# A fused eight-core transformer kernel: first output projection ahead of the fourth-order product, matrix-series steps one expert later, series sums inside the first normalisation

**Trace summary.** The page is one execution under the profiler, slowest core; times in us unless marked ns, Lnnn a source line. Parts: engine busy times, 40 slices in busy tenths (PEclk is TensorE's granted clock), DMA queues, the critical chain, the costliest instruction groups (busy, mean ns, idle before and its releaser), DMA issues.

```text
span 125.9 us, 2849 instructions; the slowest of 8 cores (124.8 to 125.9 us)
## 1 busy us (share of the span) xinstructions
PE 116.3 (92%) x1087; PEld 102.5 (81%) x1087; DVE 71.8 (57%) x258; ACT 60.3 (48%) x179; POOL 25.7 (20%) x52
## 2 busy tenths in 40 slices
PE   6969997999999999999999989969989899999992
PEld 6856896899998789787799956757978877899991
DVE  0236447724566688553479884959864876341241
ACT  4021751576346899892057361640600344387550
POOL 3135953456002000100770004001000103000000
PEclk9999999999999999959999999999999999999999
DMA  2899999999999994000000000000000000000000
GB/s 44 137 285 298 318 293 309 356 278 308 351 330 317 303 337 172 10 5 0 0 5 0 3 0 3 5 0 0 5 0 0 0 0 0 5 0 3 0 0 23
DMA packets 3472, 14.18 MB, mean 113 GB/s; under 512 B 385, under 2 KB 1154, under 8 KB 2818
## 3 DMA queue, kind: packets, MB, share of 16 engines
q1 hardware_dynamic: 3458, 14.00, 35.1%
HBM read 13.93 MB, written 0.07 MB: 111 GB/s over the span
## 4 chain that ended last, share of the span: by engine, by line
PE 65%; DVE 16%; ACT 7%; issue 4%; DMA 4%; POOL 1%; SPq 1%; POOLq 0%; DVEq 0%
PE bank L1487 15%; PE bank L1504 11%; PE bank L1273 6%; ACT hs L534 5%; DMA params<-params_in 4%; PE bank L1414 4%; PE bank L1400 4%; PE bank L1248 3%; PE bank L1240 2%; DVE rinv L835 2%; PE bank L1212 1%; PE bank L1260 1%; PE bank L1324 1%; PE bank L1378 1%; PE bank L1207 1%
## 5 line engine op out<-in xcount | busy, mean ns | idle before, releaser
L1400 PE MATMUL bank<-ones 128*128 128x128 f32 x168 | 24.5, 295 | 1.0 <-POOL ones L384 1.0
L1400 PEld LDWEIGHTS bank<-ones 128*128 128x128 f32 x168 | 22.8, 211 | 1.1 <-POOL ones L384 1.0
L1487 PE MATMUL bank<-xnT,moe 128*128 128x128 f32 x160 | 21.8, 278 | 0.3 <-DVE xnT L745 0.3
L1487 PEld LDWEIGHTS bank<-xnT,moe 128*128 128x128 f32 x160 | 19.5, 192 | 0.7 <-DVE xnT L745 0.7
L631 ACT ACTIVATE hs<-bank,moe 128x128 f32<-128x128 f32 x48 | 13.9, 367 | 8.4 <-PE bank L1487 8.4
L1504 PE MATMUL bank<-moe,hs 128*128 128x128 f32 x120 | 16.6, 277 | 0.3 <-DVE hs L1020 0.3
L1504 PEld LDWEIGHTS bank<-moe,hs 128*128 128x128 f32 x120 | 14.8, 192 | 0.7 <-DVE acc L976 0.4
L378 POOL TENSOR_TENSOR rstd<-veps,neghalf 128x1 f32<-128x1 f32 x7 | 3.9, 554 | 43.1 <-DVE veps L732 43.1
L976 DVE SCALAR_TENSOR_TENSOR acc<-bank,wgt,acc 128x128 f32<-128x128 f32 x16 | 5.6, 349 | 10.2 <-PE bank L1504 10.1
L488 ACT ACTIVATE early<-bank 128x384 f32<-128x384 f32 (+1 forms) x9 | 4.2, 467 | 5.6 <-PE bank L1414 2.5
L1414 PE MATMUL bank<-early 128*128 128x128 f32 x48 | 6.7, 283 | 0.0
(11 more groups left out here) (312 smaller groups left out, 218.7 us busy)
## 6 DMA issues: line engine op xcount, KB each, us to landing
moe<-moe_in SPq DMA_DIRECT2D x4, 1028.0 KB, 21.6
moe<-moe_in SPq DMA_DIRECT2D x4, 768.0 KB, 22.4
moe<-moe_in SPq DMA_DIRECT2D x4, 514.0 KB, 13.0
params<-params_in SPq DMA_DIRECT2D x1, 1100.0 KB, 27.5
params<-params_in SPq DMA_DIRECT2D x1, 802.0 KB, 9.7
params<-params_in SPq DMA_DIRECT2D x1, 768.0 KB, 26.1
params<-params_in SPq DMA_DIRECT2D x1, 455.0 KB, 7.2
early<-gens_in SPq DMA_DIRECT2D x1, 384.0 KB, 5.7
```

The source lines that it names most:

```text
L1400: mm(bank[ps][:, 0:128], ones[:], ones[:], start=True, stop=True)
L1487: last = mm(up_at(m, e)[:, cols], expert(m, e)[:, cols], xnT[:, n], start=True, stop=True)
```

**Starting point.**

| | before |
|---|---|
| time, median of 3 runs (lowest to highest) | 127.77 us (127.54 to 127.99) |
| the profiled execution's own time | 127.94 us |
| its span, slowest core | 125.9 us |
| spans of the eight cores | 124.8 to 125.9 us |
| PE busy | 116.3 us (92%) |
| DVE busy | 71.8 us (57%) |
| ACT busy | 60.3 us (48%) |
| POOL busy | 25.7 us (20%) |

**Computes.**

```python
x = x + _L0_xattn_ref(_layernorm(x), ctx_1024, ctx_1024, ...)   # softmax attention, out @ out_w.T + out_b
# first feed-forward
xn = (x - mu) * rsqrt(var + EPS) * ln_gamma + ln_beta
abel_out = gelu(xn @ abel_w + abel_b)
logits = xn @ moe_gate_w + moe_gate_b
topw, topi = top_k(logits, 2)
w_dense = sum(one_hot(topi, 8) * softmax(topw)[..., None], axis=-2)
h = gelu(einsum('bsd,edh->ebsh', xn, ew1) + eb1)
eo = einsum('ebsh,ehd->ebsd', h, ew2) + eb2
moe_out = einsum('ebsd,bse->bsd', eo, w_dense)
for i in range(3):
    moe_out = moe_out @ expm(gens[i])
gate = sigmoid(concatenate([abel_out, moe_out]) @ gc_w + gc_b)
x = x + abel_out * (1 - gate) + moe_out * gate
```

**Change tried.** In the first attention TensorE issues the output projection ahead of the two halves of the fourth-order product, and signals each half by itself. On VectorE the two sums behind it are parted: `series_high` stands in the layer normalisation behind the copy of x, `series_mid` behind the normalised values. The eighth-order product stands behind the transposition of the normalised values and the keys and values of the second attention. `series_sum` stands behind the scaling of the transposed values. The transposition of the sum and the first squaring go into turns 0 and 1 of the expert loop, and each later squaring, turning and rotation step goes one turn later, on TensorE, ScalarE and VectorE. The counters `up_ps`, `h_ready` and `down_ps` become one semaphore each for all three feed-forwards, with waits of `E * m + ...` in place of one semaphore for each; those hunks are left out below.

```diff
--- before.py
+++ after.py
...
@@ -630,15 +629,18 @@
                         for c in range(CHUNKS[m]):
                             last = nc.scalar.activation(hs[:, e % RING, 128 * c:128 * (c + 1)], src[:, 128 * c:128 * (c + 1)],
                                                         ACT.Gelu, bias=expert(m, e)[:, bias_at + c:bias_at + c + 1])
-                        last.then_inc(h_ready[m], 1)
+                        last.then_inc(h_ready, 1)
                     if m == 0 and e == 0:
-                        squared_half(0, 0)
-                        squared_half(0, 1).then_inc(sq_ready, 1)
+                        act.wait_ge(pw_turned, 1)
+                        copy(pw[:, 1], bank[7][:, 0:384].rearrange("p (g n) -> p g n", g=3)).then_inc(pw_ready, 1)
                         act.wait_ge(abel_ps, 1)
                         nc.scalar.activation(abel[:, 0], bank[5][:, 0:128], ACT.Gelu).then_inc(abel_ready, 1)
                     if m == 0 and e == 1:
+                        squared_half(0, 0)
+                        squared_half(0, 1).then_inc(sq_ready, 1)
+                    if m == 0 and e == 2:
                         squared_half(1, 0).then_inc(turn_ready, 1)
-                    if m == 0 and e == 2:
+                    if m == 0 and e == 3:
                         squared_half(1, 1).then_inc(sq_ready, 1)
                     if m and e == 0:
                         router()
@@ -687,8 +689,6 @@
             act.preload_act_table(ACT.Exp)
             attention(0)
             keys_values(1, 2)
-            act.wait_ge(pw_turned, 1)
-            copy(pw[:, 1], bank[7][:, 0:384].rearrange("p (g n) -> p g n", g=3)).then_inc(pw_ready, 1)
             experts(0)
             act.wait_ge(v3_ps, 1)
             copy(V3, bank[7][:]).then_inc(v3_ready, 1)
@@ -734,6 +734,7 @@
 
                     nc.vector.tensor_scalar(veps[:, 8:9], mv[:, 1, 1:2], EPS, None, ALU.add).then_inc(mv_ready, 1)
                     residual(0)
+                    series_high()
                 if n in (2, 3, 4, 5, 7):
 
                     nc.vector.tensor_scalar(xn[:, n], src, mv[:, n, 0:1], None, ALU.subtract).then_inc(xn_ready, 1)
@@ -748,6 +749,8 @@
                 dve.wait_ge(rstd_ready, n + 1 if n < 6 else n)
                 nc.vector.tensor_scalar(xn[:, n], src, mv[:, n, 0:1], rstd[:, n:n + 1], ALU.subtract,
                                         ALU.mult).then_inc(xn_ready, 1)
+                if n == 1:
+                    series_mid()
 
             def series_fourth():
                 dve.wait_ge(gens_loaded, 16)
@@ -755,17 +758,20 @@
                 nc.vector.scalar_tensor_tensor(flat(lift), flat(gen), X1 / (X2 * SCALED), flat(gen2), ALU.mult,
                                                ALU.add).then_inc(lift_ready, 1)
 
-            def series_eighth():
-
+            def series_high():
                 dve.wait_ge(gen_ps, 3)
                 dve.wait_ge(high_summed, 1)
+                nc.vector.scalar_tensor_tensor(high[:, 0], bank[6][:, 0:384].rearrange("p (g n) -> p g n", g=3), X7 / X4 * FOURTH,
+                                               high[:, 0], ALU.mult, ALU.add)
+
+            def series_mid():
+                dve.wait_ge(gen_ps, 4)
                 nc.vector.scalar_tensor_tensor(mid[:, 1], gen2[:, 1], X3 * SCALED ** 2 / FOURTH,
-                                               bank[7][:, 0:384].rearrange("p (g n) -> p g n", g=3), ALU.mult, ALU.add)
-                nc.vector.scalar_tensor_tensor(high[:, 0], bank[6][:, 0:384].rearrange("p (g n) -> p g n", g=3), X7 / X4 * FOURTH,
-                                               high[:, 0], ALU.mult, ALU.add).then_inc(mid_ready, 1)
+                                               bank[7][:, 0:384].rearrange("p (g n) -> p g n", g=3), ALU.mult,
+                                               ALU.add).then_inc(mid_ready, 1)
 
             def series_sum():
-                dve.wait_ge(gen_ps, 4)
+                dve.wait_ge(gen_ps, 5)
                 dve.wait_ge(low_summed, 1)
                 nc.vector.scalar_tensor_tensor(pw[:, 0], bank[6][:, 0:384].rearrange("p (g n) -> p g n", g=3), X4 * FOURTH,
                                                pw[:, 0], ALU.mult, ALU.add).then_inc(pw_summed, 1)
@@ -834,8 +840,6 @@
                 dve.wait_ge(av_done, K + 1)
                 link(nc.vector.reciprocal(rinv[:], sums_at(K)))
                 nc.vector.tensor_tensor(oT[:, K], values_at(K), rinv[:], ALU.mult).then_inc(oT_ready, 1)
-                if K == 0:
-                    series_eighth()
                 dve.wait_ge(out_ps, K + 1)
 
             def residual(K):
@@ -930,11 +934,11 @@
                 layer_norm([1, 3, 7][m])
                 if m == 0:
 
-                    series_sum()
                     dve.wait_ge(xnT_ps, TURN[1])
                     dve.wait_ge(gamma_made, 1)
                     nc.vector.tensor_scalar(xnT[:, 1], bank[4][:, xnT_at], gammac[:], par("ln_beta"), ALU.mult,
                                             ALU.add).then_inc(xnT_ready, 1)
+                    series_sum()
                 gate_scores(m)
                 lag = LAG[1]
                 if m == 1:
@@ -982,10 +986,10 @@
                     if m == 1 and RING <= t < E:
                         gated(t)
 
-                    if m == 0 and 0 < e < 2 * SQUARINGS - 4:
-                        squared((e + 3) // 2, (e - 1) % 2)
-                    elif m == 0 and 0 < e < 2 * SQUARINGS - 2:
-                        rotation_step(e - (2 * SQUARINGS - 4))
+                    if m == 0 and 1 < e < 2 * SQUARINGS - 3:
+                        squared((e + 2) // 2, e % 2)
+                    elif m == 0 and 1 < e < 2 * SQUARINGS - 1:
+                        rotation_step(e - (2 * SQUARINGS - 3))
                     if e == 4 and m != 1:
 
                         dve.wait_ge(acc_done[m], e + 1)
@@ -1346,8 +1350,6 @@
                     output_weights(0, 5, 0)
                     for r in range(GR):
                         values(r)
-                    pe.wait_ge(lift_ready, 1)
-                    product(gen2, lift, 6).then_inc(gen_ps, 1)
                 else:
                     pe.wait_ge(q_ready, 3)
                     pe.wait_ge(km_ready, 4)
@@ -1378,8 +1380,9 @@
                 mm(out_of(K), oT[:, K], wo_by_tile[:, K], start=False, stop=True).then_inc(out_ps, 1)
                 if K == 0:
 
-                    pe.wait_ge(mid_ready, 1)
-                    product_half(mid, high, 6, 0).then_inc(gen_ps, 1)
+                    pe.wait_ge(lift_ready, 1)
+                    product_half(gen2, lift, 6, 0).then_inc(gen_ps, 1)
+                    product_half(gen2, lift, 6, 1).then_inc(gen_ps, 1)
 
             def output_weights(K, ps, at):
                 pe.wait_ge(ident_made, 2)
@@ -1452,6 +1450,8 @@
             def experts(m):
                 n = [1, 3, 7][m]
                 turn_norm(n)
+                if m == 0:
+                    keys_values(1, 2)
                 if m:
                     if m == 1:
                         pe.wait_ge(ctx_copied, 2)
@@ -1459,10 +1459,8 @@
                     keep_clock(1)
                 else:
 
-                    pe.wait_ge(pw_summed, 1)
-                    for i in range(3):
-                        last = nc.tensor.transpose(bank[7][:, 128 * i:128 * (i + 1)], pw[:, 0, i, :], ident)
-                    last.then_inc(pw_turned, 1)
+                    pe.wait_ge(mid_ready, 1)
+                    product_half(mid, high, 6, 0).then_inc(gen_ps, 1)
                 pe.wait_ge(xnT_ready, TURN[n])
                 w1 = MOE_W[m][0]
                 def router():
@@ -1532,12 +1530,17 @@
                         down(t - lag)
 
                     if m == 0 and t == 0:
+                        abelian()
+                        pe.wait_ge(pw_summed, 1)
+                        for i in range(3):
+                            last = nc.tensor.transpose(bank[7][:, 128 * i:128 * (i + 1)], pw[:, 0, i, :], ident)
+                        last.then_inc(pw_turned, 1)
+                    elif m == 0 and t == 1:
                         squaring(0, (0, 1))
-                        abelian()
-                    elif m == 0 and t < 2 * SQUARINGS - 2:
-                        squaring((t + 1) // 2) if t % 2 else turned(t // 2)
-                    elif m == 0 and t < 2 * SQUARINGS:
-                        rotation_step(t - (2 * SQUARINGS - 2))
+                    elif m == 0 and t < 2 * SQUARINGS - 1:
+                        turned((t - 1) // 2) if t % 2 else squaring(t // 2)
+                    elif m == 0 and t < 2 * SQUARINGS + 1:
+                        rotation_step(t - (2 * SQUARINGS - 1))
                     if m == 1 and t == 6:
                         pe.wait_ge(wabs_ready, 3)
                         mm(bank[4][:, 0:3], ones[:], wabs[:], start=True, stop=True).then_inc(wtot_ps, 1)
@@ -1621,7 +1624,6 @@
             attention(0)
 
             pe.wait_ge(params_loaded[2], 16)
```

(27 more changed lines are left out.)

**After the run.** Change in run time: +0.62%.

The changed kernel takes 128.38 us, the median of 17 runs (127.84 to 129.91), against 127.56 us (127.22 to 139.24) for the kernel before, timed beside it. The ratio is 1.0062 with a 95% interval of 1.0035 to 1.0089, which is 0.79 us of 127.56 (0.45 to 1.14). The ratio leaves out the slow executions, those over 1.5% above the fastest of the same kernel or with the cores of one die behind at a lower clock. The profiled execution took 128.34 us; its slowest core, core 3, had a span of 126.3 us (125.9 before).

A forecast was written before the change was run, and what follows sets the result against it. Bound first by VectorE's softmax end and the normalisation, then by TensorE, busy all through the expert loop. +0.1 us to the last turns and +0.65 in the tail, about +0.75 together: 128.5 us, between 127.8 and 129.0.

The forecast's parts named there:

- The gain at the head: First attention: output product issued first runs at about 18.75 instead of 19.73 us, so the normalisation begins about 1.0 us earlier.
- one more sum in the normalisation: VectorE, layer normalisation: one added sum of the series inside it takes back some 0.15 us of the gain.
- The idle time that the new order costs TensorE behind the reciprocal: Before the projection: the 12 passes no longer fill the 0.96 us reciprocal, so TensorE idles about 0.45 us.
- What of it reaches the loop: Start of the expert loop: the first up product comes only about 0.25 us earlier.
- keys, values and eighth-order product: TensorE: keys and eighth-order product now stand before the router, so the first up product comes only about 0.25 us earlier.
- the gate scores stay where they were: Ahead of the first activation: the sum that waits for the eighth-order product holds the gate scores in their old place.
- The 0.3 us wait of the first squaring for ScalarE's copy: Expert loop, TensorE: the first squaring waits some 0.3 us for ScalarE's copy.
- The last turns: Last turns of the expert loop: TensorE is expected about 0.1 us later than before.
- The end of the loop: Tail of the expert loop, the costliest term: +0.65 us, last matmul at about 38.6 instead of 37.85 us.
- The wait of the second rotation: Tail: the second rotation waits for VectorE's weighted sum and copy of the first, about 0.3 us of idle TensorE.
- The gate column: Tail, VectorE: second rotation's copy and the gate column (0.29 us) now stand between the last two experts' products.

**Why the prediction was right, and what it had wrong.**

The forecast was 128.5 us, 0.75 us slower, and 128.38 us was measured, 0.79 us slower (0.45 to 1.14). The direction and the place hold, but the traces show 0.42 us, and the parts of the forecast do not add up to that. That the forecast difference came within 0.04 us of the measured one is in part luck.

**The main cause** is that TensorE and VectorE take the two rotation steps one turn later, into the last two experts. With only these two steps moved, the kernel before went from 127.16 to 127.55 us (ratio 1.0032, 1.0017 to 1.0046), and its first feed-forward ended 0.29 us later; the whole change makes it end 0.42 us later. The stretch from expert 5's down product to the last product grew from 2.45 to 3.06 us, and it was 3.06 us in the kernel with the rotations alone moved too. The reason is a serial chain of two engines: first rotation, copy, second rotation, copy, gate column, last products. The second rotation now waits 0.21 us for the copy of the first, and the last products wait 0.40 us for the gate column. Before, the second rotation did not wait, and the last products waited 0.31 us, by the times for expert 6's weighted product. So the waits grew by 0.30 us. The other 0.31 us of the longer stretch are the first rotation and its wait, which were ahead of expert 5's down product before. The Trainium skill, "TensorE: Matmul & The Clock Gate", section "The mechanism", says that matmuls start and end strictly in program order. The trace agrees: ScalarE had the operand of expert 7's down product ready at 35.78 us, but it was issued at 36.48 us, only behind the rotation that waited until 36.26.

**The gain at the head** was put at 1.0 us for the start of the normalisation. It was 0.92 us, 1.87 against 2.79 us after the start of the first attention's reciprocal. The 0.15 us that one more sum in the normalisation was to take back did not appear: from the first statistics to the normalised values it took 1.40 us in both kernels. The idle time that the new order costs TensorE behind the reciprocal was forecast as 0.45 us and was 0.35 us.

**What of it reaches the loop** was put at 0.25 us for the first up product. It was 0.50 us. After its gain of 0.85 us at the head, the forecast left 0.6 us for the keys, values and eighth-order product that now stand ahead of the router. From the transposition of the normalised values to the router it took 1.18 us (0.83 before), so they cost 0.35 us. The forecast that the gate scores stay where they were, as the sum ahead of them waits for that product, was nearly right: they came 0.15 us earlier, and the first expert's activation 0.19 us. The 0.3 us wait of the first squaring for ScalarE's copy was 0.32 us.

**The last turns** were forecast 0.1 us later. Expert 5's down product came 0.18 us earlier, but 0.31 us of that is the first rotation with its wait, no longer ahead of it, as in the kernel with the rotations alone moved. Taken like for like, the loop was 0.13 us behind, close to the 0.1 forecast. The 0.50 us gained at the first up product are lost in the turns: the three transpositions now stand in them (0.33 us), and the first squaring waits 0.32 us.

**The end of the loop**, put at 0.65 us, is the term that was mis-sized: it was 0.30 us. The wait of the second rotation was forecast as 0.3 us and was 0.21 us. The gate column was counted with its 0.29 us on top, as if TensorE had not waited there before; it had, for 0.31 us, and the wait only grew to 0.40 us. So the sum is 0.13 + 0.30 = 0.43 us, not 0.75 us, and every core's trace shows 0.42.

**The new head has a cost too.** With the series steps of the changed kernel put back by one turn, the end took 2.46 us again, but the first feed-forward still ended 0.34 us later than before and only 0.08 us earlier than in the changed kernel. The sum of the series is ready later behind the new head, so the copy of it, now ahead of the first activation, and the second squaring (0.32 us of idle TensorE) lost what the end had won. The delay is therefore the cause of what the end costs, but undoing it alone does not bring the time back.

**What stays open** is the rest of the measured 0.79 us. 0.42 us is 0.33%, just under the interval's 0.35%. Both kernels lose the granted clock for about 3 us in the second attention on some cores (in the profiled executions six before and four after). Core 3 of the changed kernel, in the columns stretch, length, busy us of PE, PEld, DVE, ACT and POOL, granted clock, DMA share, GB/s:

```profile
53.00:54.00 1.00, 1.00 (x10) 0.97 (x9) 0.17 (x1) 0.99 (x2) 0.00 (x0) 1.00 0.00 0
54.00:55.00 1.00, 0.51 (x4) 0.25 (x3) 0.66 (x2) 0.97 (x5) 0.00 (x0) 0.52 0.00 0
55.00:56.00 1.00, 1.00 (x15) 0.80 (x15) 1.00 (x3) 1.00 (x4) 0.00 (x0) 0.50 0.07 16
```

From `logt` to the second attention's reciprocal, cores that keep the clock take 4.6 us in both kernels; with the drop they take up to 5.05 us before and up to 5.21 us after, in one execution each. On cores that keep it, the last instruction of VectorE comes 105.85 us after the first reciprocal before and 106.24 to 106.29 us after, which is again 0.4 us. On cores that lose it, the medians are 106.23 us before and 106.8 us after, about 0.6 us apart, and the slowest core sets the time. On another chip the cores of the undisturbed die showed +0.35 us, and the slowest of them +0.4 us. So 0.4 us is shown, and the counters that the three feed-forwards now share cost nothing that these traces show behind the first. That a costlier drop, or luck of the drop or of the cores' starts, in the timed runs makes up the rest is only argued, and three filler matmuls meant to test it did not hold the clock.

**What to carry to other kernels.**

Starting a stage earlier is worth only what the busiest engine can do with it: 0.92 us at the normalisation was 0.50 us at the first expert product and 0.19 us at the first expert's activation, which waits for another engine. When steps of a side chain are moved one turn later in a software pipeline, look at the last turns first: what hid between other work now has no work to hide in, and two engines hand it back and forth. When counting it, credit the wait that already stood at the same place: the gate column took 0.29 us, but the wait ahead of the last products grew by only 0.09 us.

**What was not expected of the hardware.**

With the series steps alone delayed and the old head kept, three transpositions (0.33 us of TensorE) had left a stretch that already had 0.87 us of idle time ahead of it, and a second gap of 0.70 us opened there (at most 0.33 us before). On seven of eight cores the granted clock then fell to 0.50 for about 3 us, and the first feed-forward ended 1.28 us later than on the one core that kept its clock (23.26 against 21.98 us). The same program on the same chip gave both outcomes, core by core.

A pair of passes with a contraction of one partition took longer than its two passes, and so did the pair ahead of it. In the changed kernel the pair ahead of the bias row starts at 16.97 us, the bias row at 17.39 and the next product at 17.80: 0.42 and 0.41 us for two passes each, where two passes of a full contraction take 0.22 us elsewhere (18.44 to 18.66). No run here tests the reason.
